# Attention scores of a one-layer vision transformer: mask products on 64-row tiles, shifted scores of both halves interleaved on four 32-row tiles

## The edit

The masks and the maxima no longer form one contraction over 104 rows. They are laid out twice, in partitions 0 to 63 and 64 to 127, each 64-row tile with the maxima of 8 heads (high parts in rows 0 to 7, low parts in rows 32 to 39) and the 40 mask rows around them. Bank `j` of a score tile uses tile `j`, in the shifted and in the plain scores. The products of half 0 and half 1 in the shifted scores, each on 32-row tiles, are issued in turn, so that both halves end together. The transposed maxima carry the query masks along, the low part is two instructions, and the output projection moves ahead of both halves of the plain scores. The tables are zeroed on GpSimd and loaded by 12 small transfers instead of three.

```diff
@@ turn_max
-                pe.transpose(scores[1][0:HEADS, 0, 0:n], row_max[0:n, :], ident_sb[0:n, 0:n]).then_inc(mt_done, 1)
+                pe.transpose(scores[1][:, 0, 0:n], row_max[0:n, :, :].rearrange("p j r -> p (j r)"), ident_sb[0:n, 0:n]).then_inc(mt_done, 1)
@@ shifted_scores
-                for b in range(2):
-                    for s in range(8):
-                        at = (b * 8 + s) * ROWS
-                        pe.matmul(scores[b][:, s // 4, (s % 4) * ROWS:(s % 4 + 1) * ROWS],
-                                  aux_keys_wide[:, at:at + WIDE], aux_bf[:, :],
-                                  start=(s % 4 == 0), stop=False, skip_group_check=True)
-                    for half in range(HALVES):
-                        for k, (ks, qs) in enumerate(products):
+                for s in range(4):
+                    for b in range(2):
+                        at = (b * 4 + s) * ROWS
+                        for j in range(2):
+                            tile = slice(TILE * j, TILE * (j + 1))
+                            pe.matmul(scores[b][:, j, s * ROWS:(s + 1) * ROWS],
+                                      aux_keys_wide[tile, at:at + WIDE], aux_bf[tile, :],
+                                      start=(s == 0), stop=False, skip_group_check=True)
+                for half in range(HALVES):
+                    for k, (ks, qs) in enumerate(products):
+                        for b in range(2):
                             for j in range(2):
                                 r = 32 * (2 * b + j)
                                 mm = pe.matmul(heads_of(b, j, half, n),
                                                ks[r:r + 32, half, p, 0:n], qs[r:r + 32, p, half, :, :],
                                                start=False, stop=(half == 1 and k == 2), skip_group_check=True)
-                    mm.then_inc(shifted_done, 1)
+                            if half == 1 and k == 2:
+                                mm.then_inc(shifted_done, 1)
@@ plain_scores
+                if runs(g, -2):
+                    output_projection(g - 2)
                 for b in range(2):
-                    if b == 1 and runs(g, -2):
-                        output_projection(g - 2)
                     wait(pe, exp_done, 2 * g - 1 + b)
                     for j in range(2):
-                        pe.matmul(scores[b][0:n, j, 0:4 * ROWS], aux_bf[MASK_ROW:AUX, 0:n],
-                                  aux_keys_bf[MASK_ROW:AUX, 0:4, :], start=True, stop=False, skip_group_check=True)
+                        tile = slice(TILE * j, TILE * (j + 1))
+                        pe.matmul(scores[b][0:n, j, 0:4 * ROWS], plain_queries[tile, 0:n],
+                                  plain_keys[tile, :, :], start=True, stop=False, skip_group_check=True)
@@ high_max, low_max
-                dve.tensor_copy(aux_bf[0:HEADS, 0:n], scores[1][0:HEADS, 0, 0:n]).then_inc(shift_high, 1)
+                dve.tensor_copy(aux_bf[:, 0:n], scores[1][:, 0, 0:n]).then_inc(shift_high, 1)
-                dve.tensor_tensor(aux_bf[32:32 + HEADS, 0:n], scores[1][0:HEADS, 0, 0:n], aux_bf[0:HEADS, 0:n],
-                                  ALU.subtract).then_inc(shift_ready, 1)
+                for r in (0, TILE):
+                    ins = dve.tensor_tensor(aux_bf[r + LOW_AT:r + LOW_AT + SLOTS, 0:n], scores[1][r:r + SLOTS, 0, 0:n],
+                                            aux_bf[r:r + SLOTS, 0:n], ALU.subtract)
+                ins.then_inc(shift_ready, 1)
@@ loads
-            sp.dma_start(aux_queries_sb[:, :], aux_queries).then_inc(masks_loaded, 16)
-            sp.dma_start(aux_slots_sb[:, :], aux_slots).then_inc(masks_loaded, 16)
-            sp.dma_start(mask_keys_sb[:, :], mask_keys).then_inc(masks_loaded, 16)
+            sp.wait_ge(tables_zeroed, 3)
+            for table, source in ((mask_queries_sb, aux_queries), (mask_keys_sb, mask_keys)):
+                for r in (0, TILE):
+                    sp.dma_start(table[r + SLOTS:r + LOW_AT, :], source[MASK_ROW:MASK_ROW + SOME, :]).then_inc(masks_loaded, 16)
+                    sp.dma_start(table[r + LOW_AT + SLOTS:r + LOW_AT + SLOTS + REST, :], source[MASK_ROW + SOME:AUX, :]).then_inc(masks_loaded, 16)
+            for r in (0, LOW_AT, TILE, TILE + LOW_AT):
+                sp.dma_start(slots_sb[r:r + SLOTS, :], aux_slots[0:SLOTS, 0:SLOTS]).then_inc(slots_loaded, 16)
```

More of the change, by code:

```diff
@@ L71 @@
 AUX = MASK_ROW + TOKENS + PER_GROUP
+TILE = 64
+SLOTS = HEADS // 2
+LOW_AT = 32
+SOME = LOW_AT - SLOTS
+REST = AUX - MASK_ROW - SOME
 VW = HEAD + 1
@@ L107, in vit_block @@
         parity_sb = sb("parity_sb", [128, 2])
[L108 to L113, removed]
+        slots_sb = sb("slots_sb", [128, SLOTS])
+        mask_keys_sb = sb("mask_keys_sb", [128, ROWS])
+        mask_queries_sb = sb("mask_queries_sb", [128, ROWS])
+        aux_keys_wide = sb("aux_keys_wide", [128, SLOTS * ROWS + WIDE - ROWS], BF16)
+        plain_keys = sb("plain_keys", [128, 4, ROWS], BF16)
+        plain_queries = sb("plain_queries", [128, ROWS], BF16)
+        aux_bf = sb("aux_bf", [128, ROWS], BF16)
         minus_half = sb("minus_half", [128, 1])
@@ L146, in vit_block @@
         v_rest = sb("v_rest", [ROWS, HEADS, HEAD])
-        row_max = sb("row_max", [ROWS, HEADS])
+        row_max = sb("row_max", [ROWS, 2, TILE])
         probs = sb("probs", [ROWS, HEADS, ROWS])
@@ L182, in vit_block @@
         row_terms_loaded = sem("row_terms_loaded")
-        masks_loaded = sem("masks_loaded")
+        masks_loaded, slots_loaded = sem("masks_loaded"), sem("slots_loaded")
+        tables_zeroed, masks_turned, max_masks_ready = [
+            sem(n) for n in ("tables_zeroed", "masks_turned", "max_masks_ready")]
         consts_loaded = sem("consts_loaded")
@@ L343, in turn_max, with turn_masks @@
                 pe.wait_ge(max_ready, 2 * g + 2)
-                pe.transpose(scores[1][0:HEADS, 0, 0:n], row_max[0:n, :], ident_sb[0:n, 0:n]).then_inc(mt_done, 1)
+                pe.transpose(scores[1][:, 0, 0:n], row_max[0:n, :, :].rearrange("p j r -> p (j r)"), ident_sb[0:n, 0:n]).then_inc(mt_done, 1)
+            def turn_masks():
+                pe.wait_ge(masks_loaded, 128)
+                pe.transpose(bank[0][0:ROWS, 256:384], mask_queries_sb[:, :], ident_sb[:, :]).then_inc(masks_turned, 1)
             def patches(g, p):
@@ L574, in step @@
                 if isinstance(i, int) and i == -1:
+                    turn_masks()
                     pe.wait_ge(masks_ready, 2)
@@ L583, in spread_amax @@
                 pe.wait_ge(col_ready, n + 1)
+                if n == 0:
+                    pe.wait_ge(max_masks_ready, 1)
                 pe.matmul(bank[0][:, 0:rows], amax_col[0:rows, n:n + 1].to_broadcast([rows, 128]),
@@ L790, in convert_masks, with convert_slots @@
             def convert_masks():
-                act.wait_ge(masks_loaded, 48)
-                act.activation(aux_bf[:, :], aux_queries_sb[:, :], ACT.Copy).then_inc(masks_ready, 1)
-                act.activation(aux_keys_bf[MASK_ROW:AUX, 0:4, :], mask_keys_of(4), ACT.Copy).then_inc(masks_ready, 1)
+                act.wait_ge(masks_loaded, 128)
+                act.activation(plain_queries[:, :], mask_queries_sb[:, :], ACT.Copy).then_inc(masks_ready, 1)
+                act.activation(plain_keys[:, :, :], mask_keys_sb[:, :].rearrange("p (o t) -> p o t", o=1).to_broadcast([128, 4, ROWS]),
+                               ACT.Copy).then_inc(masks_ready, 1)
                 act.wait_ge(pool_consts, 5)
[L797 to L805, removed]
+            def convert_slots():
+                act.wait_ge(slots_loaded, 64)
+                for s in range(SLOTS):
+                    ins = act.activation(aux_keys_wide[:, s * ROWS:(s + 1) * ROWS], mask_keys_sb[:, :], ACT.Identity,
+                                         bias=slots_sb[:, s:s + 1])
+                ins.then_inc(masks_ready, 1)
             def convert_late():
-                convert_other_masks()
+                convert_slots()
                 act.wait_ge(late_weights_loaded, 32)
@@ L832, in _ @@
             pool.memset(minus_one[:, :], -1.0).then_inc(pool_consts, 1)
-            pool.memset(aux_keys_wide[:, HEADS * ROWS:], 0.0).then_inc(warm_ready, 1)
+            pool.memset(aux_keys_wide[:, SLOTS * ROWS:], 0.0).then_inc(warm_ready, 1)
+            for table in (mask_queries_sb, mask_keys_sb, slots_sb):
+                pool.memset(table[:, :], 0.0).then_inc(tables_zeroed, 1)
             for p in range(2):
@@ L940, in low_max, with max_masks @@
                 dve.wait_ge(shift_high, g + 1)
-                dve.tensor_tensor(aux_bf[32:32 + HEADS, 0:n], scores[1][0:HEADS, 0, 0:n], aux_bf[0:HEADS, 0:n],
-                                  ALU.subtract).then_inc(shift_ready, 1)
+                for r in (0, TILE):
+                    ins = dve.tensor_tensor(aux_bf[r + LOW_AT:r + LOW_AT + SLOTS, 0:n], scores[1][r:r + SLOTS, 0, 0:n],
+                                            aux_bf[r:r + SLOTS, 0:n], ALU.subtract)
```

(9 more changed lines are left out.)

## The computation

```python
def layer(h):                                    # h: 64 images x 37 tokens x 256
    x = layernorm(h)
    k, q, v = proj(x, W_key), proj(x, W_query), proj(x, W_value)   # 16 heads of 16
    scores = einsum('bhqd,bhkd->bhqk', q, k) * hd ** -0.5
    scores = where(tril, scores, -inf)           # causal
    weight = softmax(scores)                     # exp(score - row maximum) / sum
    h = h + einsum('bhqk,bhkd->bhqd', weight, v) @ W_proj * c ** -0.5
    return h + fp8_ffn(layernorm(h))             # one scale for all rows
...
h = concat(cls_tok, patches(x) @ W.T + b + pos)  # 36 patches of 768 and one token
```

## Baseline

| what | value |
|---|---|
| median of three runs | 323.91 us |
| profiled execution: its time, its span | 323.2 us, 321.4 us |
| TensorE busy | 290.6 us (90%) |
| VectorE, ScalarE, GpSimd busy | 236.4, 186.7, 198.4 us |
| 20 to 270 us: granted TensorE clock | 1.00 |
| 120 to 240 us: TensorE busy | 118.32 us of 120 |
| 270 to 290 us: TensorE busy, granted clock | 10.61 us of 20, 0.77 |
| 290 us to the end: TensorE busy, granted clock | 20.24 us of 32, 0.50 |

### Its profile

One profiled execution on the slowest core, in us unless ns is written; L12 is line 12 of the kernel. 1 busy time (PEld: TensorE's weight loads), 2 busy tenths in 40 slices (PEclk: granted clock), 3 DMA queues, 4 the chain that ended last, 5 costly groups with the idle time before them and its releaser, 6 DMA issues.

```text
span 321.4 us, 8070 instructions
## 1 busy us (share of the span) xinstructions
PE 290.6 (90%) x3094; PEld 234.4 (73%) x3094; DVE 236.4 (74%) x567; ACT 186.7 (58%) x320; POOL 198.4 (62%) x261
## 2 busy tenths in 40 slices
PE   7599999999999999999999999999999999527773
PEld 4567688788779778878887887887797777314442
DVE  3347577878778888787787787787787756667882
ACT  4347764763783584575556647637725842069972
POOL 4444867977976976986787678679566655200000
PEclk9789999999999999999999999999999999955555
DMA  7702030030030020110300300300000000002332
GB/s 246 232 1 87 0 88 4 2 87 0 2 88 2 5 82 3 42 47 2 83 4 2 87 3 0 88 2 2 0 4 2 2 0 2 2 1 58 85 85 78
DMA packets 8047, 12.94 MB, mean 40 GB/s; under 512 B 1579, under 2 KB 4297, under 8 KB 8009
## 3 DMA queue, kind: packets, MB, share of 16 engines
q1 hardware_dynamic: 8008, 12.42, 13.3%
HBM read 9.99 MB, written 2.42 MB: 39 GB/s over the span
## 4 chain that ended last, share of the span: by engine, by line
PE 72%; ACT 11%; issue 6%; DVE 4%; DMA 3%; POOL 2%; SPq 1%; POOLq 0%; ACTq 0%
PE bank L359 12%; PE scores L472 10%; PE bank L407 10%; PE scores L465 6%; PE bank L435 6%; PE bank L486 6%; PE scores L502 5%; PE bank L396 5%; PE scores L507 4%; DMA x_sb<-x_groups 3%; PE bank L517 2%; ACT ln_high L665 2%; ACT ffn_t L773 1%; PE bank L376 1%; PE bank L443 1%
## 5 line engine op out<-in xcount | busy, mean ns | idle before, releaser
L894 POOL TENSOR_TENSOR probs_low<-probs,probs_high 111x888 f16<-111x888 f32 (+1 forms) x44 | 79.6, 1829 | 12.4 <-ACT probs_high L711 12.4
L1004 DVE TENSOR_REDUCE row_max<-scores 111x8 f32<-111x888 f32 (+1 forms) x44 | 46.1, 1048 | 12.2 <-PE scores L507 12.1
L711 ACT ACTIVATE probs<-scores 111x888 f32<-111x888 f32 (+1 forms) x44 | 39.7, 902 | 10.9 <-PE scores L472 10.9
L855 POOL TENSOR_TENSOR var_eps<-mean_var,eps_col 111x1 f32<-111x1 f32 (+1 forms) x44 | 9.4, 214 | 51.2 <-DVE mean_var L1018 27.1
L711 ACT ACTIVATE probs_high<-scores 111x888 f16<-111x888 f32 (+1 forms) x44 | 39.8, 905 | 0.0
L359 PE MATMUL bank<-w_tok_high,x_high 128*111 128x256 f32 (+1 forms) x120 | 35.3, 294 | 0.5 <-DVE h L961 0.5
L359 PE MATMUL bank<-w_tok_high,x_low 128*111 128x256 f32 (+1 forms) x120 | 33.7, 281 | 0.0
L359 PE MATMUL bank<-w_tok_low,x_high 128*111 128x256 f32 (+1 forms) x120 | 33.7, 281 | 0.0
L872 POOL TENSOR_TENSOR x_low<-x_sb,x_high 128x666 fp32r<-128x666 f32 (+1 forms) x20 | 31.4, 1575 | 2.8 <-ACT x_high L646 2.8
L1037 DVE TENSOR_REDUCE weighted<-bank 111x68 f32<-111x204 f32 (+1 forms) x88 | 27.5, 362 | 5.8 <-PE bank L396 5.8
L646 ACT ACTIVATE x_high<-x_sb 128x666 fp32r<-128x666 f32 (+1 forms) x22 | 16.1, 737 | 24.3 <-PE bank L359 18.1
(11 more groups left out here) (144 smaller groups left out, 821.0 us busy)
## 6 DMA issues: line engine op xcount, KB each, us to landing
x_sb<-x_groups SPq DMA_DIRECT2D x22, 333.0 KB, 2.9
out<-h SPq DMA_DIRECT2D x10, 192.0 KB
w_tok_sb<-w_tok SPq DMA_DIRECT2D x2, 384.0 KB, 3.8
out<-h SPq DMA_DIRECT2D x10, 30.0 KB
w_k_sb<-w_k SPq DMA_DIRECT2D x1, 256.0 KB, 7.8
w_q_sb<-w_q SPq DMA_DIRECT2D x1, 256.0 KB, 8.0
w_v_sb<-w_v SPq DMA_DIRECT2D x1, 256.0 KB, 8.2
w_ffn_sb<-w_ffn SPq DMA_DIRECT2D x1, 256.0 KB, 7.4
```

Of the source, the lines that this page charges most:

```text
L711: ins = act.activation(dst[:, :, 0:n].rearrange("p (j s) t -> p j s t", j=2), scores[b][0:n, :, 0:4 * ROWS].rearrange("p j (s t) -> p j s ...
L894: pool.tensor_tensor(slots_of(probs_low, b, n), probs[0:n, part, 0:n], slots_of(probs_high, b, n), ALU.subtract).then_inc(probs_low_ready, 1)
L1004: dve.tensor_reduce(row_max[0:n, b * 8:(b + 1) * 8].rearrange("p (j s) -> p j s", j=2), scores[b][0:n, :, 0:4 * ROWS].rearrange("p j (s t) ...
```

## On the chip

The edit cost 4.3% of the run time.

The changed kernel takes 338.22 us (median of four runs, 337.20 to 339.07) against 324.49 us before: 1.043 times as long, 95% interval 1.037 to 1.048. The change makes the kernel 13.7 us slower.

A forecast was written before the change was run, and what follows sets the result against it. TensorE was taken to bound the first pass, with the exponentials' chain behind it: 323.9 - 6.6 (11 pairs) + 0.3 (start) = 317.6 us. Predicted 317.5 us, 8 times in 10 between 311 and 322 us.

The forecast's parts named there:

- The work that the change takes off TensorE: First pass: shorter shifted scores and mask products take 1.7 us of TensorE's work off each group, 37 us over 22 groups.
- 2.6 us of shifted scores down to 1.3 us for both halves: Shifted scores of one group: two halves of 1.3 us each, run together, estimated at 1.3 us for all.
- 0.2 us off each half of the plain scores: Plain mask products: one pass on two tiles, 0.37 us instead of 0.58 us for two, about 0.2 us less each half.
- That most of it would not show: Second plain scores await the last exponential, so only 0.3 us shows in an even group, 0.5 us in an odd one.
- the steps where the prediction saw no slack: Even groups: the last exponential ends at 129.55 us and the second plain scores start at 129.62 us.
- The sum from this: Per pair of groups 0.3 + 0.5 - 0.2 (longer low part of the maxima) = 0.6 us, over 11 pairs 6.6 us.
- The step that failed: First pass: TensorE's granted clock is 1.00 throughout before the change; the forecast sum has no term for a lower one.
- the strongest way to slower: New TensorE pauses over 1 us per group lower the clock to 0.95 over 250 us: 13 us, 331 us; slower 0.10.

## Afterwards

### Why the prediction was wrong

**The main cause.** TensorE's granted clock, 1.00 through the whole first pass before, falls to half again and again after the change and averages 0.90 there. It falls behind pauses of TensorE that the shorter shifted scores open: 1.30 us in front of the second half's plain scores, in every other step, each time with a fall behind it (nine of nine between 40 and 260 us), and in the steps between 0.6 to 1.05 us in front of the output projection, where TensorE now comes too early for keys that VectorE prepares (two of eight with a fall behind them). With both kinds filled by products that compute nothing, and all else of the change kept, the kernel took 319.8 us instead of 338.2 us, at a clock of 0.99. So the fallen clock costs 18.4 us, with the filler's own time and one fall that is left still in the 319.8 us; the change without it is 4.4 us faster than the 324.2 us of before. The same shows without filler: with the scores half after half and the rest of the change kept, two groups took 22.49 us where the clock stayed up and 25.43 us where it fell, in one execution.

**The work that the change takes off TensorE was sized rightly.** The prediction took 2.6 us of shifted scores down to 1.3 us for both halves; the trace has 1.30 us. It also took 0.2 us off each half of the plain scores; their mask products went from 0.51 to 0.32 us. By the Trainium skill, TensorE: Matmul & The Clock Gate, Part 3 on packing small matmuls, products on different 32-row groups run at the same time; this trace agrees: with the products of both halves issued in turn, twice as many took 1.30 us, where one half alone took 1.3 us before.

**That most of it would not show, held.** The prediction said that the four exponentials start when the first half of the shifted scores is done, that this moment stays, and that they gate the second plain scores. After the change they start 1.40 us after the shifted scores began (1.41 us before), and in the steps where the prediction saw no slack TensorE stands 1.30 us in front of the second plain scores, as much as it had saved. The sum from this was 0.6 us a pair of groups and 317.6 us in all; with the clock kept up, a pair took 22.30 us against 22.80 us, 0.5 us less, and the kernel 319.8 us, with the filler in it and one fall left near its start.

**The step that failed is the clock.** The prediction's sum let the new pauses cost nothing but the time saved and kept the granted clock at 1.00; the runs show a mean of 0.90 and 18.4 us for it. The prediction named a fallen clock as the strongest way to slower, with pauses of over 1 us in each group, a mean clock of 0.95 and 331 us, but gave slower a chance of only 0.10. Pauses of that size came: 1.5 us in one step of a pair and 1.1 us in the next. The profile had a warning: in the stretch from 270 to 290 us TensorE was busy for 10.61 us of 20 and had a clock of 0.77. The mean was 0.90, lower than even that case assumed. The Trainium skill, in the same page's section on a second HAM failure mode, tells of a kernel whose short idle stretches between groups of products make the clock go to and fro; this trace agrees, with pauses of at most 1.3 us and the clock at 0.50 for nearly 7 us behind one.

**It is not peculiar to this change.** The kernel before, with five of six products of the values and of the output projection left out, took 369.7 us, 14% more, at a clock of 0.76: less work, nothing of the change, and the clock down. How much of that loss is the clock's was not tested by filling its pauses.

**Which part did it.** Of the three parts the masks on 64-row tiles alone gave 317.3 us, 2.3% less than before, at a clock of 1.00. Masks and interleaved scores, with the projection in its old place, gave 336.9 us; masks and the projection ahead, scores half after half, about 329 us in its two shorter runs of four, and 320.0 us at a clock of 0.99 with its pauses filled. Each order by itself gives away what the masks gain and more. That the masks alone land on the predicted 317.6 us does not bear the prediction out: it was made for all three parts, and their pauses are what it priced wrong.

**What stays open.** Pauses of 0.3 us, one in a step, left the clock at 1.00 in the kernel with the masks alone. In the one with the projection ahead and the scores half after half, three of 0.48, 0.32 and 0.27 us near each other were followed by a fall, while three of 0.46, 0.34 and 0.27 us later in the same run were not. And the kernel with products left out had smaller pauses than the changed one but the lower clock. So no length or sum of pauses by itself foretells the fall; what else counts was not separated.

### What to carry to other kernels

Here TensorE was full and another engine's chain set the pace right behind it. Work taken off TensorE in front of that chain turned into a pause, and the clock halved for up to nearly 7 us of full work behind it. Before making such a stretch shorter, ask what will fill it: keep filler ready, which two runs here show to work, or find real work for the gap, which was not tried; and price the clock before the microseconds. Try the parts of a change singly: here one part was worth 2.3% and the two that went with it turned that into a loss of 4.3%.

### What the runs showed of the hardware

- The price of one fall, from one run with both kinds of pair: 22.49 us without, 25.43 us with, so 2.94 us for a fall of nearly 7 us.
- Leaving out an estimated 1.4 us of TensorE's work in each group made the kernel 45.5 us longer, at a clock of 0.76 in its first pass against 1.00.
- The same pauses do not always bring a fall: in one run, three of 0.48, 0.32 and 0.27 us did, and three of 0.46, 0.34 and 0.27 us did not.
- Products of zeros keep the clock up nearly as well as real ones did: 0.99 in both filled kernels between 20 and 260 us, 1.00 in the kernel before.
- Sixteen mask products on two 64-row tiles take as long as eight over 104 rows did: the first real products start 0.49 us after them in both (101.28 - 100.79 us; 124.83 - 124.34 us before).
